# VectorE's order in each double step, the shares of projection matmuls, and the place of the norm's first sums in a fused transformer layer

**Trace summary.** The page is one execution under the profiler, slowest core; times in us unless marked ns, Lnnn a source line. Parts: engine busy times, 40 slices in busy tenths (PEclk is TensorE's granted clock), DMA queues, the critical chain, the costliest instruction groups (busy, mean ns, idle before and its releaser), DMA issues.

```text
span 2020.6 us, 24416 instructions; the slowest of 8 cores (2009.6 to 2020.6 us)
## 1 busy us (share of the span) xinstructions
PE 1837.7 (91%) x8847; PEld 809.3 (40%) x9026; DVE 391.4 (19%) x635; ACT 478.2 (24%) x723; POOL 179.1 (9%) x292
## 2 busy tenths in 40 slices
PE   5998888999176999999999999999998999999994
PEld 2333333344033444444444444444433444444441
DVE  0133333135061111111111111111135000000008
ACT  0266666554011111111111111111134000000001
POOL 3000000013310000000000000000000000000000
PEclk9999999999588999999999999999999999999997
DMA  9525531515666787878888888878890554455434
GB/s 146 77 48 92 88 58 47 141 24 105 102 86 105 91 96 89 98 90 97 92 91 94 90 94 89 95 91 98 90 96 6 92 89 74 75 91 94 75 58 167
DMA packets 85266, 178.02 MB, mean 88 GB/s; under 512 B 12288, under 2 KB 45184, under 8 KB 85152
## 3 DMA queue, kind: packets, MB, share of 16 engines
q0 software_dynamic: 40064, 130.29, 49.0%
q1 hardware_dynamic: 45088, 46.17, 13.5%
HBM read 273.01 MB, written 12.59 MB: 141 GB/s over the span
## 4 chain that ended last, share of the span: by engine, by line
PE 81%; issue 5%; DMA 4%; DVE 4%; ACT 3%; SPq 2%; POOL 1%; DVEq 0%; ACTq 0%; POOLq 0%
PE ps L533 21%; PE ps L549 21%; PE ps L611 20%; PE ps L389 8%; PE ps L402 2%; DVE zmix L863 2%; DMA wkv<-wkv 2%; ACT e L642 2%; PE ps L418 2%; DMA x2scratch<-x2s 1%; PE ps L519 1%; DMA zin<-zst 1%; SPq L992 1%; PE ps L421 1%; PE ps L565 1%
## 5 line engine op out<-in xcount | busy, mean ns | idle before, releaser
L533 PE MATMUL ps<-xm,wslot 128*128 128x512 bf16 x2008 | 462.8, 380 | 15.9 <-DVE xm L835 13.7
L549 PE MATMUL ps<-xm,wslot 128*128 128x512 bf16 x2006 | 465.1, 382 | 2.2
L611 PE MATMUL ps<-zmix,wslot 128*128 128x512 bf16 x2007 | 454.3, 379 | 3.1 <-DVE zmix L863 0.9
L533 PEld LDWEIGHTS ps<-xm,wslot 128*128 128x128 bf16 x2048 | 200.9, 98 | 257.5 <-issue 17.5
L549 PEld LDWEIGHTS ps<-xm,wslot 128*128 128x128 bf16 x2048 | 201.6, 98 | 244.8 <-issue 6.0
L611 PEld LDWEIGHTS ps<-zmix,wslot 128*128 128x128 bf16 x2048 | 200.1, 98 | 243.1 <-issue 1.8
L855 DVE SCALAR_TENSOR_TENSOR hact<-ps,fmisc,silu 128x512 bf16<-128x512 f32 x128 | 96.1, 751 | 775.4 <-ACT silu L705 775.4
L705 ACT ACTIVATE silu<-ps,fmisc 128x512 f32<-128x512 f32 x128 | 88.0, 687 | 409.0 <-PE ps L549 400.4
L692 ACT CAST zt<-ps 128x512 bf16<-128x512 f32 x128 | 75.0, 586 | 411.7 <-PE ps L519 402.8
L642 ACT ACTIVATE e<-ps 128x1024 bf16<-128x1024 f32 x192 | 148.3, 808 | 86.0 <-PE ps L402 85.7
L389 PE MATMUL ps<-xbuf,wq 128*128 128x512 bf16 x482 | 120.0, 380 | 5.9 <-issue 3.5
(11 more groups left out here) (81 smaller groups left out, 872.5 us busy)
## 6 DMA issues: line engine op xcount, KB each, us to landing
wslot<-wu POOLq DMA_DIRECT2D x68, 512.0 KB, 10.9
wslot<-wg POOLq DMA_DIRECT2D x68, 512.0 KB, 8.3
wslot<-wd POOLq DMA_DIRECT2D x64, 512.0 KB, 5.5
zmix<-zt SPq DMA_DIRECT2D x256, 64.0 KB, 8.7
wq<-wq POOLq DMA_DIRECT2D x16, 512.0 KB, 5.1
wo<-wo POOLq DMA_DIRECT2D x16, 512.0 KB, 8.0
r<-x SPq DMA_DIRECT2D x8, 1024.0 KB, 9.5
y<-yt SPq DMA_DIRECT2D x32, 256.0 KB, 2.5
```

The costliest lines, as they stand in the source:

```text
L533: mm = t.matmul(pU[i % 2], w93[at_u % SLOTS][:, k, :], xm3[half][:, k, :], start=(k == 0), stop=(k == 15))
L549: mm = t.matmul(pG[i % 2], w93[at_g % SLOTS][:, k, :], xm3[half][:, k, :], start=(k == 0), stop=(k == 15))
L611: mm = t.matmul(pU[d % 2], w93[at_d % SLOTS][:, v % 16, :], z3[half][:, v, :], start=(v == 0), stop=(v == 63))
```

**Timings so far.**

| | before |
|---|---|
| time, median of 3 runs (lowest to highest) | 2113.36 us (2023.06 to 2213.62) |
| the profiled execution: its time; its span | 2022.19 us; 2020.6 us |
| spans of the 8 cores | 2009.6 to 2020.6 us |
| busy, share of the span: TensorE, VectorE, ScalarE, GpSimd | 91%, 19%, 24%, 9% |
| chain that ended last, by engine | PE 81%, issue 5%, DMA 4%, DVE 4%, ACT 3%, SPq 2% |
| 150 to 200 us (attention): PE, DVE, ACT busy; granted clock | 43.43, 16.46, 32.99 of 50 us; 1.00 |
| 500 to 550 us: PE, DVE, ACT busy; granted clock | 10.50, 4.03, 3.91 of 50 us; 0.63 |

**Task.**

```python
# 8 sequences of 1024 tokens (4 x 2048 rows, cut by cu_seqlens), 2048 wide, 32 heads of 64, 8 heads of K and V
q, k, v = x @ Wq.T, x @ Wk.T, x @ Wv.T
a = softmax(causal(q @ k.T / 8)) @ v            # by head, in one sequence
x = layernorm(x + a @ Wo.T)
z = fwht(x * SU_ug) / 64                        # Walsh-Hadamard transform over 2048
h = silu(z @ W_gate.T * s_g) * (z @ W_up.T * s_u)   # 8192 wide
f = fwht(h * SU_dp) / 64 @ W_down.T * s_d
y = layernorm(x + f)
```

**Change tried.** It makes three edits. In VectorE's program the masks of a double step come ahead of its `take`s. The weights by which `fill_plan` shares out the projection matmuls are formed anew: each double step's weight is a constant plus the excess of its exponentials (with 0.6 where a logarithm or a reciprocal falls in it) over its own matmuls. And `behind` of the first half no longer follows the first tile of O in `REST`; from the second on, up to two follow each tile, where before all that were due followed at once. The number of matmuls and of evictions is the same.

```diff
--- before.py
+++ after.py
@@ -149,8 +149,10 @@
     for d in range(NS // 2):
         gi, kt = STEPS[2 * d]
         h = GROUPS[gi][1]
-        cost.append(sum(0.1 + 0.9 * (512 - first_col(h, kt + a)) / 512 for a in range(2))
-                    + (1.2 if 2 * d + 1 == LAST[gi] else 0.0))
+        cols = [512 - first_col(h, kt + a) for a in range(2)]
+        matmuls = 0.35 + sum(0.00125 * c for c in cols)
+        exps = sum(0.165 + 0.00167 * c for c in cols) + (0.6 if kt < 4 else 0.0)
+        cost.append(0.45 + max(0.0, exps - matmuls))
         need.append(max(16 * (gj + 1) for gj in range(32) if FIRST[gj] <= max(0, 2 * d + 4)))
     plan, pos, want = [], 16, 16.0
     for d in range(NS // 2):
@@ -493,9 +495,10 @@
         for j, k in REST:
             job(j, k)
             if k == 15:
-                while next_b < JOBS[j][1]:
-                    behind(0, next_b)
-                    next_b += 1
+                for b in range(2):
+                    if j != REST[0][0] and next_b < JOBS[j][1]:
+                        behind(0, next_b)
+                        next_b += 1
                 if JOBS[j][1] == 12:
                     t.wait_ge(cz_in, 16)
                     t.matmul(pM[1][:, 0:16], hadA, czin[:, :], start=True, stop=True).then_inc(pe_c, 1)
@@ -781,14 +784,15 @@
             for gi in range(32):
                 if LAST[gi] + 5 == 2 * d:
                     apply(gi)
+            if 1 <= d < NS // 2 + 1:
+                for n in (2 * d - 2, 2 * d - 1):
+                    if on_diagonal(n):
+                        mask(n)
             if d < NS // 2:
                 for j, k in FILLS[d]:
                     if k == 15:
                         take(j)
             if 1 <= d < NS // 2 + 1:
-                for n in (2 * d - 2, 2 * d - 1):
-                    if on_diagonal(n):
-                        mask(n)
                 if 2 * d - 1 == LAST[STEPS[2 * d - 1][0]]:
                     drain(STEPS[2 * d - 1][0])
         v.wait_ge(pe_c, 1)
```

**Estimate beforehand.** TensorE was taken to set the time in attention, busy 43 of 50 us, so only its idle could be won: 18 + 4 + 2 = 24 us, less 2, is 22 off 2022, so 2000 us; range 1985 to 2095 us.

**Outcome.** Faster: a run takes 1.6% less time than it did.

| | before | after |
|---|---|---|
| time, runs that enter the ratio | 2022.41 and 2023.06 us | 1988.79, 1989.13 and 1992.37 us |
| median of all (lowest to highest) | 2068.21 us (2022.41 to 2213.62), 4 runs | 1990.75 us (1988.79 to 2117.84), 4 runs |
| span of the profiled execution | 2020.6 us | 1987.3 us |

The ratio of the times is 0.9839, with a 95% interval of 0.981 to 0.9867: 1.6% less, clear of the noise, about 33 us. The highest times of either kernel come from executions in which the cores of a die ran at a lower clock, and are left out of the ratio.

A forecast was written before the change was run, and what follows sets the result against it.

The forecast's parts named there:

- the bound: Over all short waits named, without the transform's 38 us: taking every one away would give 34 us, so over 2% hardly possible.
- I take 18 us of the 20.3 off: Attention: masks put ahead of Q's evictions run under scores and projection matmuls, removing 18 of 20.3 us of TensorE's waits.
- The eviction now comes after them, and nothing waits for it soon: Attention, VectorE's program: Q's eviction follows the masks without causing a wait, as its group is four steps away or more.
- I take 4 us off, since thin double steps get less cover in return: Attention: new shares of projection matmuls cut TensorE's 9.5 us of waits for exponentials by 4 us; diagonal double steps get fewer.
- I count 2 us: First tile: later first sums remove a 2.9 us wait, counted as 2 us because ScalarE starts its next tiles later.
- so it moves earlier rather than absorbing the gain; I take 2 us back for it: Behind attention: the 38.2 us wait for the transform's transfers starts from what TensorE finished and moves earlier; 2 us given back.

**Why the prediction was right in its main mechanism and too small in its sum.**

It forecast 2000 us, a gain of 22 us or 1.1%, and called a difference within 2% likeliest. Measured were 1990.75 us and 1.6%, about 33 us. The direction held, and the bound on it too: taking away every short wait named could give at most 34 us, and so hardly more than 2%. That the 33 us come so close to the 34 is in part luck. On the slowest cores only 29.7 us of these waits went (20.3 for masks, 6.8 for exponentials, 2.6 for sums), and some of the gain is the clock of TensorE, which the bound didn't count.

**The main cause** is the masks' new place in VectorE's program. Before, an eviction of Q that waits for its projection's last matmul stood ahead of two masks whose inputs were long there, and TensorE's values waited up to 1.2 us for those masks, 20.3 us in all. With the masks moved ahead alone the kernel took 0.9904 of the time before (0.9878 to 0.993), and attention, from the first to the last scores, took 254.5 us for 273.6, 19.1 us less in the mean of the cores. This is more than half of the 33 us. In the kernel before, the exponentials of a pair of masks had ended at 235.07 us, and yet the masks ran only at 238.15 us, when the eviction begun at 237.54 us was ending. This is the last of those exponentials:

```profile
234.69 0.38 ACT L642 ACTIVATE e<-ps 128x256 bf16<-128x256 f32 x1
```

By the Trainium skill, "TensorE: Matmul & The Clock Gate", section "Architectural detail: the array is 16× 32×32, not 1× 128×128", VectorE takes its instructions strictly first in, first out. This trace agrees, with 3.08 us between the end of the exponentials and the masks.

**Step by step:**

- *"I take 18 us of the 20.3 off"* for the masks: all of it went, 21.0 us in the mean of the cores. By itself the edit was worth 19.1 us, since about 2.5 us came back as waits for exponentials (9.0 to 10.0 us before, 11.2 to 12.7 us then). Nearly right.
- *"The eviction now comes after them, and nothing waits for it soon"*: right. After the change TensorE's only wait for an eviction of Q in attention is 0.9 us, the one that was there before.
- *"I take 4 us off, since thin double steps get less cover in return"* for the new shares of projection matmuls: mis-sized. The waits for exponentials fell by 6.8 us, from 9.5 to 2.7, and with the shares alone attention was 7.6 us shorter, the kernel at 0.9961 (0.9947 to 0.9976). The cover that was feared for isn't needed: in a diagonal double step with three projection matmuls in it, the values started with no idle time, since the masks are ready when the double step begins, and no wait of the values for a mask is left on any core. In the whole change attention took 245.2 us, 28.4 less than before; beyond the 19.1 us of the masks alone, the shares thus gave 9.3 us, as they also took away the 2.5 us that had come back.
- *"I count 2 us"* for the first sums of the norm a tile later: the largest miss, as a share of its term. With that edit alone the stretch from the last scores to the up projection took 130.2 us for 135.4, about 5 us less. The waits for the sums fell by 2.6 us, from 3.9 to 1.3. The rest is the clock, which the prediction put at nothing: the 2.9 us wait also sent TensorE's granted clock from 1.00 to 0.50, its lower level of 1.2 GHz, for 3 to 7 us by core. The prediction read the length of the wait in the list of waits and not the clock behind it. With the wait filled by 13 matmuls of no use the clock stayed at 1.00 on all cores, and the same stretch was 1.8 us shorter with more work in it. The Trainium skill, "TensorE: Matmul & The Clock Gate", section "What's actually happening", has these two levels, the lower one after idleness. This trace agrees, with 0.50 behind the wait and 1.00 from 373 us on.
- *"so it moves earlier rather than absorbing the gain; I take 2 us back for it"* for the wait for the transform's transfers: right in kind. That wait was 38.2 us before and 38.1 us after on the slowest core, while from core to core it lies between 27 and 38 us before and between 24 and 38 us after. No 2 us can be told from that.

Measured terms, in the mean of the cores: masks 19.1, shares 9.3, first sums 5.4 in the whole change, which is 33.8 us, against 18, 4 and 2, less 2. The step that failed is the sizing of the last two: the shares, put at 4 us, gave 9.3, and the first sums, put at 2 us, gave 5.4, for a wait of 2.9 us and a clock at half behind it.

**What to carry to other kernels.**

In the program of an engine that works in order, put first what has its inputs already and what the bottleneck needs next; an operation that waits for the end of work still running belongs behind it. When waits of the bottleneck in one stage have separate causes, remove them together: moving the masks alone turned about 2.5 us of its gain into waits for exponentials, until the new shares were there too. Beside every wait of TensorE of some microseconds read the granted clock of the stretch behind it, and price both.

**What the runs showed of the hardware that was not expected.**

After an idle stretch of only 2.9 us TensorE ran at half its clock, in all eight cores, and was back at 1.00 after 3 to 7 us. On cores 0, 2, 4 and 6 the clock fell while TensorE still waited; on the other four it fell 0.7 to 1.9 us after the first sum had begun at full clock, and there another gap of 0.84 us followed the first sum. A gap of 0.46 us in the same place, with the first sums later, left it at 1.00, and so did a gap of 0.84 us with the long wait filled. And eight cores with TensorE busy for 348.3 us or more of 350 kept a granted clock of 1.00 in the up projection (this is the kernel after, core 0, from 650 to 1,000 us):

```profile
650.00:1000.00 350.00, 350.00 (x1624) 158.62 (x1622) 36.79 (x49) 62.33 (x98) 25.38 (x48) 1.00 0.81 91
```
